# Two state-space layers as one chunk stream, and a rewritten expert stage

**Profile.** One profiled execution on the slowest core, in us unless ns is written; L12 is line 12 of the kernel. 1 busy time (PEld: TensorE's weight loads), 2 busy tenths in 40 slices (PEclk: granted clock), 3 DMA queues, 4 the chain that ended last, 5 costly groups with the idle time before them and its releaser, 6 DMA issues. The chain is left out here.

```text
span 2958.6 us, 33324 instructions
## 1 busy us (share of the span) xinstructions
PE 2478.5 (84%) x8804; PEld 1532.0 (52%) x8804; DVE 2103.6 (71%) x3013; ACT 1636.5 (55%) x3709; POOL 1836.4 (62%) x941
## 2 busy tenths in 40 slices
PE   2799999999999998478999999999999865119993
PEld 1455555555555554255555555555655435116662
DVE  1688888888888889338888888888888864671113
ACT  4666666666676765166667666666667611003220
POOL 0477777777777777317777777777777750015661
PEclk9899999999999999789999999999999985559996
DMA  6266677767667666416676766677776666204454
GB/s 195 54 123 129 127 134 140 141 136 136 127 130 136 132 131 128 99 37 128 129 133 131 137 126 130 126 133 139 141 138 131 125 103 194 71 17 85 98 97 129
DMA packets 225791, 360.85 MB, mean 122 GB/s; under 512 B 14384, under 2 KB 138288, under 8 KB 225264
## 3 DMA queue, kind: packets, MB, share of 16 engines
q0 software_dynamic: 147536, 221.80, 46.5%
q1 hardware_dynamic: 74000, 133.55, 13.6%
q10 hardware_dynamic: 4128, 4.19, 0.5%
HBM read 132.48 MB, written 34.08 MB: 56 GB/s over the span
## 5 line engine op out<-in xcount | busy, mean ns | idle before, releaser
L968 POOL TENSOR_TENSOR da<-da,cb 128x1024 f32<-128x1024 f32 x512 | 1342.6, 2622 | 336.9 <-DVE first L885 275.2
L880 DVE TENSOR_TENSOR_SCAN da<-da,pv 128x512 f32<-128x512 f32 x1024 | 1194.0, 1208 | 17.7
L701 PE MATMUL pv<-mv,ut 128*128 128x512 f32 x2048 | 1019.1, 614 | 86.4 <-DVE da L880 85.2
L503 ACT ACTIVATE da<-dl,rate 128x256 f32<-128x256 f32 x2048 | 851.0, 496 | 78.6 <-PE pY L721 69.7
L701 PEld LDWEIGHTS pv<-mv,ut 128*128 128x128 f32 x2048 | 372.6, 192 | 460.2 <-DVE da L880 250.6
L721 PE MATMUL pY<-da,ident 128*128 128x256 f32 x1024 | 258.8, 398 | 49.2 <-DMA da<-da 49.2
L987 POOL DMA_DIRECT2D da<-da x128 | 164.6, 1286 | 205.0 <-DMA da<-da 198.2
L609 PE MATMUL pp<-xnT,w_in 128*128 128x256 f32 x1024 | 262.2, 403 | 3.7 <-ACT xnT L402 3.7
L609 PEld LDWEIGHTS pp<-xnT,w_in 128*128 128x128 f32 x1024 | 206.7, 204 | 105.3 <-issue 74.9
L874 DVE TENSOR_TENSOR pv<-pv,first 128x16 f32<-128x16 f32 x512 | 91.3, 178 | 228.9 <-PE pv L701 213.3
L721 PEld LDWEIGHTS pY<-da,ident 128*128 128x128 f32 x1024 | 203.8, 200 | 96.9 <-DMA da<-da 54.3
(11 more groups left out here) (154 smaller groups left out, 2770.4 us busy)
## 6 DMA issues: line engine op xcount, KB each, us to landing
da<-da POOLq DMA_DIRECT2D x128, 1024.0 KB, 8.3
cb<-c_rows SPq DMA_DIRECT2D x128, 512.0 KB, 3.9
da<-da POOLq DMA_DIRECT2D x128, 512.0 KB, 5.5
x_in<-seq SPq DMA_DIRECT2D x32, 256.0 KB, 2.8
xo<-seq SPq DMA_DIRECT2D x32, 256.0 KB, 3.0
seq<-xo SPq DMA_DIRECT2D x32, 256.0 KB, 3.4
w<-in_w SPq DMA_DIRECT2D x16, 512.0 KB, 5.8
da<-in_x ACTq DMA_DIRECT2D x2, 2048.0 KB, 21.5
```

Source lines behind the costliest of these rows:

```text
L503: ins_ = act.activation(da[et][:, :, n, :], dl[q][:, et, :].rearrange("p (b t) -> p b t", b=NB), ACT.Exp, scale=rate[:, et, n:n + 1])
L701: mm = pe.matmul(pv[u % 2][:, h * HN:(h + 1) * HN, :], ut[q][b][:, et * P:(et + 1) * P], mv[q][b][:, h * HN:(h + 1) * HN, :], start=True, ...
L880: dve.tensor_tensor_scan(a[:, to], a[:, to], v[:, to], 0.0, ALU.mult, ALU.add).then_inc(s["scan_done"], 1)
L968: pool.tensor_tensor(h, h, cb[:, b, :], ALU.mult).then_inc(s["p_done"], 1)
```

**Old kernel.**

- Time, median of 3 runs: 2959.85 us (2959.44 to 2966.75)
- Profiled execution: 2960.43 us, span 2958.6 us
- PE busy: 2478.5 us (84%)
- DVE busy: 2103.6 us (71%)
- POOL busy: 1836.4 us (62%)
- ACT busy: 1636.5 us (55%)
- Mean granted TensorE clock: 0.922

**Computes.**

```python
for i in range(2):                                   # the layers, D_INNER = 512, D_STATE = 16
    xn = x * rsqrt(mean(x * x, -1) + 1e-5) * norm_w[i]
    xb, z = split(xn @ in_w.T, 2)                    # 512 channels each
    xb = silu(causal_conv4(xb) + conv_b)
    delta_r, Bm, Cm = split(xb @ xp_w.T)             # 16, 16, 16
    delta = softplus(delta_r @ dtw.T + dtb)
    v = 0.6 * v + delta * Bm * xb                    # per token, 512 x 16
    h = exp(delta * -exp(a_log)) * h + v
    y = (h . Cm + dp * xb) * silu(z)
    x = x + y @ ow.T
x = layernorm(x0 + x)
probs = softmax(x @ choice_w.T)                      # 4096 x 8
G, I = top_k(probs.T, 1024)
out = scatter_add(I, G * (silu(x[I] @ w1) @ w2))     # per expert, 256 -> 512 -> 256
x = layernorm(x + out)
```

**Change tried.** In the layers: the loop over layers goes. One run of 32 chunks (front half once, drain once, two hardware loops of 12 chunks) covers both layers; the first layer-1 chunk follows the last layer-0 chunk in the same slots. `prm` and `rate` exist once per layer; `w_in` (in two halves), `w_xp`/`w_dt`, `w_out`, `wdiag` and `skip` are overwritten once layer 0's last reader is done, in chunks NC-2 to NC+1. 1/RMS is made per chunk: Square with a sum two chunks ahead, then exp(-0.5 ln(...)), in place of Square of the stored result and one Sqrt and reciprocal for all tokens. At the start only chunk 0 of x is loaded first; the copy of x into `seq` comes later, on GpSimd's queue, as do the carry constants.

In the expert stage: groups of four tiles, all of x and x2 resident in SBUF with every load queued at once, ScalarE applies the normalisation (scale and bias) in place of VectorE, the `total` table is written from SBUF, search rounds are unrolled with the digit shift off the chain, lists are made expert by expert with the later ones between the experts' matmuls, loops over experts are unrolled, and each function table of ScalarE is loaded ahead by a one-column activation.

```diff
-        def layers(eng, prologue, front, main, post, tail=2):
-            with eng.Fori(0, NL) as l:
-                prologue(l)
-                front(l * NC, 0, 0)
-                main(l * NC, 0, 0)
-                main(l * NC + 1, 1, 1)
-                with eng.Fori(0, (NC - 2 - tail) // 2) as i:
-                    for j in range(2):
-                        main(l * NC + 2 * i + 2 + j, 2 + j, 2 * i + 2 + j)
-                for c in range(NC - tail, NC):
-                    main(l * NC + c, c, c)
-                post(l * NC + NC - 1, NC - 1, NC - 1)
+        def chunks(prologue, front, main, post):
+            def steady(eng, start):
+                with eng.Fori(0, (NC - 4) // 2) as i:
+                    for j in range(2):
+                        main(2 * i + (start + j), start + j)
+            def run(eng):
+                prologue()
+                front(0, 0)
+                for c in (0, 1):
+                    main(c, c)
+                steady(eng, 2)
+                for c in range(NC - 2, NC + 2):
+                    main(c, c)
+                steady(eng, NC + 2)
+                for c in (GC - 2, GC - 1):
+                    main(c, c)
+                post(GC - 1, GC - 1)
...
+            def set_next_diag(g, c):
+                if c == NC - 2:
+                    act.wait_ge(s["proj_done"], job_conv(NC - 1, NC - 1, 1) + 1)
+                    set_diag(1)
+            def set_next_skip(g, c):
+                if c == NC:
+                    act.wait_ge(s["skip_done"], ET * NC)
+                    set_skip(1)
+            def square(g, c):
                 act.wait_ge(s["x_loaded"], 16 * (g + 1))
                 for j in range(TJ):
-                    i = act.activation(x_in[:, j, :], x_in[:, j, :], ACT.Copy,
-                                       scale=rstd[:, bass.ds(cc * TJ + j, 1)])
+                    i = act.activation(xnT[c % 2][:, j, :], x_in[:, j, :], ACT.Square,
+                                       accum_out=ssq[:, j:j + 1])
+                i.then_inc(s["sq_done"], 1)
+            def x_norm(g, c):
+                act.wait_ge(s["sq_done"], g + 1)
+                act.activation(ln_ssq[:], ssq[:], ACT.Ln, scale=1.0 / D, bias=eps_col[:, 0:1]
+                               ).then_inc(s["ln_ssq_done"], 1)
+                act.wait_ge(s["ln_ssq_done"], g + 1)
+                act.activation(rstd[:], ln_ssq[:], ACT.Exp, scale=-0.5).then_inc(s["rstd_done"], 1)
+                act.wait_ge(s["rstd_done"], g + 1)
+                for j in range(TJ):
+                    i = act.activation(x_in[:, j, :], x_in[:, j, :], ACT.Copy, scale=rstd[:, j:j + 1])
                 i.then_inc(s["xn_done"], 1)
...
                      ("own", z_silu(1)),
+                     ("pre", square),
                      ("front", xc_silu),
                      ("own", exp_ln),
                      ("own", exps(2, 8, N)),
                      ("pre", x_norm),
                      ("front", dbc_copy),
                      ("front", softplus_in),
-                     ("late", square),
+                     ("own", set_next_skip),
...
-GRP = 8
+GRP = 4
...
+            place_in_group(0)
+            place_in_slot(0)
+            for e in range(1, 4):
+                place_in_group(e)
+            choose(0)
+            place_in_slot(1)
+            for e in range(4, 7):
+                place_in_group(e)
+            choose(1)
+            place_in_slot(2)
+            place_in_group(7)
+            choose(2)
+            place_in_slot(3)
+            choose(3)
+            for e in range(NX):
+                weigh(e)
+                if e + 4 < NX:
+                    place_in_slot(e + 4)
+                    choose(e + 4)
...
+            make_list(0)
+            make_list(1)
+            for e in range(NX):
+                hidden(e)
+                if e == 0:
+                    make_list(2)
+                    make_list(3)
+                elif e + 3 < NX:
+                    make_list(e + 3)
+                result(e)
```

More of the change, by code:

```diff
@@ L41 @@
 NC = T // TC
+GC = NL * NC
 BT = 64
@@ L242, in _, with start_x, load_w_x, load_w_z @@
         def _(sp):
[L243 to L253, removed]
+            def start_x(c):
+                sp.dma_start(x_in[:], ins["x"][c * TC:(c + 1) * TC, :].rearrange(
+                    "(j p) d -> p j d", p=P)).then_inc(s["x_loaded"], 16)
+            def load_w_x(l):
+                sp.dma_start(w_in[:, :, 0:E], ins["w_in"][l, :, :, 0:E]).then_inc(s["w_x_loaded"], 16)
+            def load_w_z(l):
+                sp.dma_start(w_in[:, :, E:2 * E], ins["w_in"][l, :, :, E:2 * E]).then_inc(s["w_z_loaded"], 16)
+            def load_w_xp(l):
+                sp.dma_start(w_xp[:], ins["w_xp"][l]).then_inc(s["w_xp_loaded"], 16)
+                sp.dma_start(w_dt[:], ins["w_dt"][l]).then_inc(s["w_xp_loaded"], 16)
+            def load_w_out(l):
+                sp.dma_start(w_out[:], ins["w_out"][l]).then_inc(s["w_out_loaded"], 16)
+            def load_x(g, c):
                 if c:
@@ L294, in store_xo, with prologue @@
                     "(j p) d -> p j d", p=P), xo[:]).then_inc(s["xo_stored"], 16)
[L296 to L311, removed]
+            def prologue():
+                start_x(0)
+                load_w_x(0)
+                load_w_xp(0)
+                for l in range(NL):
+                    sp.dma_start(rate[l][:], ins["a_log"][l]).then_inc(s["rate_loaded"], 16)
+                sp.dma_start(tri[:], ins["tri"]).then_inc(s["const_loaded"], 16)
+                load_w_z(0)
+                load_w_out(0)
             items = [("front", store_c),
@@ L334, in post @@
[L334 to L343, removed]
+                    if f is load_c and c == NC - 2:
+                        sp.wait_ge(s["proj_done"], job_dt(NC - 1, 1) + 1)
+                        load_w_xp(1)
+                    if f is load_c and c == NC - 1:
+                        sp.wait_ge(s["proj_done"], job_z(NC - 1, NC - 1, 1) + 1)
+                        load_w_z(1)
@@ new lines, in main, with front, post @@
+                    if f is load_c and c == NC + 1:
+                        sp.wait_ge(s["out_done"], NC)
+                        load_w_out(1)
+                    if 0 <= c + d <= GC - 1:
+                        f(g + d, c + d)
+            def front(g, c):
+                sp.wait_ge(s["proj_done"], job_xt(0, 0) + 1)
+                start_x(1)
+                store_c(0, 0)
+                load_c(0, 0)
+                load_x(2, 2)
+            def post(g, c):
+                store_xo(g - 1, c - 1)
+                load_xo(g, c)
+                store_xo(g, c)
@@ L346, in _ @@
+            chunks(prologue, front, main, post)(sp)
+            sp.wait_ge(s["xo_stored"], 16 * GC)
         @block.scalar
         def _(act):
[L349 to L355, removed]
@@ L369, in prologue @@
[L369 to L378, removed]
+                                   scale=prm[l][:, P_DP + e:P_DP + e + 1]).then_inc(s["skip_set"], 1)
@@ new lines, in set_rates @@
+            def set_rates(g, c):
+                act.wait_ge(s["rate_loaded"], 16 * NL)
+                for l in range(NL):
+                    act.activation(rate[l][:], rate[l][:], ACT.Exp).then_inc(s["rate"], 1)
+                act.wait_ge(s["rate"], NL)
+            def set_next_diag(g, c):
+                if c == NC - 2:
+                    act.wait_ge(s["proj_done"], job_conv(NC - 1, NC - 1, 1) + 1)
[4 more added lines that the diff above has]
+                    set_skip(1)
@@ L486, in f @@
                     act.wait_ge(s["proj_done"], job_u(g, c, b) + 1)
-                    rows = BT if (b == 0 and c == 0) else BT + N
+                    rows = BT if b == 0 and starts_layer(c) else BT + N
                     act.activation(ut[q][b][0:rows, :], flat[j % 2][0:rows, :], ACT.Copy
@@ L637, in z_part, with f @@
             def z_part(i):
-                def f(g, c, cc):
+                def f(g, c):
+                    if i == 0 and starts_layer(c):
+                        pe.wait_ge(s["w_z_loaded"], 16 * (c // NC + 1))
                     slot = ring(job_z(g, c, i), job_z(0, c, i))
@@ L694, in v_unit @@
                 et, b = unit(u)
+                if u == 0 and c == 0:
+                    pe.wait_ge(s["carry_loaded"], 16 * (2 * NB))
+                    pe.wait_ge(s["padded"], 2 * NB)
+                if u == 0 and c == NC:
+                    pe.wait_ge(s["ut_zeroed"], 1)
                 if et == 0:
@@ L785, in main, with post @@
                         f()
-            def post(g, c, cc):
-                skip_term(2)(g, c, cc)
-                n_sum(2)(g, c, cc)
+                if c == NC + 1:
+                    pe.wait_ge(s["w_out_loaded"], 32)
+            def post(g, c):
+                skip_term(2)(g, c)
+                n_sum(2)(g, c)
                 for j in range(TJ):
-                    out_proj(j)(g - 1, c - 1, cc - 1)
-                skip_term(3)(g, c, cc)
```

(192 more changed lines are left out.)

549 lines of the change are left out of this document (255 added, 294 removed).

**After the run.** Change in run time: -6.6%.

The changed kernel takes 2769.61 us (median of 4 runs, 2766.07 to 2770.23), the kernel before 2962.68 us in the same comparison. The ratio is 0.9345 with a 95% interval of 0.9329 to 0.9362: 193 us less. The profiled execution took 2766.07 us, its span is 2764.3 us.

A forecast was written before the change was run, and what follows sets the result against it. Inside the layers TensorE was taken to set the pace (993.59 of 1050 us busy). Terms summed as 36 + 85 + 20 + 4 + 38 + 7 - 8 - 5 = 177 us, so 2960 - 177 = 2783 us, range 2752 to 2822.

The forecast's parts named there:

- The boundary: Between layer 0's last scans and layer 1's first carry step: the 95 us gap closes in one pipeline; 85 us off.
- The cost per chunk: In the layers: one Ln, one Exp and their waits added on ScalarE, 32 chunks; 5 us more in the sum.
- The strongest way to a slower kernel: ScalarE's ordered squares, Ln, Exp add 6.5 us per chunk, 208 us in all: 2986 us; slower by over 0.3%: 0.03.
- The start: First carry step, at 88.78 us behind loading and squaring all of x: with one chunk squared, 36 us less.
- Layer norm and logits: Expert stage, first input to the search's first count, 74 us: queued loads and ScalarE normalising take 20 us off.
- The search: Search rounds of the expert stage: one step less in each of 15 rounds, 4 us less.
- The lists: Before the first gather: only part of hot_val and hot_p is needed for expert 0; 38 us less with hot_g's share.
- The experts: Between the experts' matmuls: six lists move in at an estimated 1.3 us each, 8 us more.
- The tail: After the last scatter, some 43 us: with all its loads queued, an estimated 7 us less.

**Why the prediction was right, and where its terms were off.**

The forecast was 2783 us in a range of 2752 to 2822; 2769.61 us came, 193 us off the time before where 177 were summed. Direction and size held, and the largest term was the largest. How close the sum came is in part luck: counted over the whole span, the layers, the search, the experts and the tail came out 34.6 us better than forecast, the start, the layer norm with the drain before it and the lists 17.2 us worse.

The main cause of the gain is that one chunk stream now runs through both layers. Before, 95.2 us passed between the last scan of layer 0 and the first carry step of layer 1; now 0.55 us. With the stream cut there again, and all else kept, the kernel took 2844.3 us in place of 2769.6, so 75 of the 193 us hang on the drain and refill alone. In that kernel's gap of 78.0 us, 28.8 were the drain (the last work on chunks 14 and 15 after their scans) and 43.6 the refill (the front half of chunk 16 before its first scan). TensorE worked 14.9 us of the one and 25.8 of the other, VectorE 4.5 and 8.2. Of the other 17 us, 13 lay where the kernel before had its barrier with the weight loads, diagonals and 1/RMS of all tokens, which the in-place replacement and 1/RMS by chunk take away. With the old expert stage under the new layers the kernel took 2824.2 us: 136 us of the gain lie in the layers. The start, the search and the tail were not changed by themselves in a run; their shares are read from the two traces.

**The boundary, forecast at 85 us: mis-sized.** The step took 10 us off the 95 for the full front halves of layer 0's last chunks, the diagonals and the weight loads. That cost was real: chunk 15, the last of layer 0, took 69.7 us in place of 59.8, chunk 14 71.4 in place of 70.0. What the step left out is the other edge. The first chunk of a layer was slow (80.5 us for chunk 16), and in the stream it takes 68.9. With the stream cut it is slow again, and there VectorE waits 13.5 us for the first v behind TensorE's work for the next chunk, where it waits 2.0 us in the stream. The two edges cancel, and the whole gap counts. From the first carry step to the last scan the layers gained 104.4 us, against 80 forecast for the boundary and the cost per chunk together.

**The cost per chunk, forecast at 5 us in all: it didn't come.** ScalarE is 13.4 us busier in the same 1050 us, but the median chunk takes 69.1 us, before 69.5 us. TensorE sets the pace (999.88 of 1050 us busy) and ScalarE had room. The strongest way to a slower kernel, 6.5 us more per chunk because Square, Ln and Exp stand in order between what TensorE waits for, is refuted by the same number.

**The start, forecast at 36 us: 33.2 us.** The first carry step moved from 88.78 to 55.56 us. Right in mechanism; ScalarE waited until 9.77 us for the parameters before it could scale chunk 0.

**Layer norm and logits, forecast at 20 us: 11.0.** The stretch that was priced, from the first load of the layers' result to the first count of the search, took 74.2 us before and 63.2 after; from the last scan it is 12.2 us, from the last residual 14.9. Here the step failed that queued loads would end the serial order. They did for the loads, but ScalarE now holds the normalisation and the copies of TensorE's transposes in one queue. The timeline of the changed kernel, PE and ScalarE in two neighbouring groups:

```profile
2334.63 2.06 ACT L1205 ACTIVATE xs<-xs,nb,rs 128x256 f32<-128x256 f32 x4
...
2336.75 1.11 PE L1271 MATMUL pX<-ident,xs 128*128 128x128 f32 x4 [1.14 <-ACT xs L1205]
...
2340.35 0.60 ACT L1219 ACTIVATE xT<-pX 128x512 f32<-128x512 f32 x1 [1.86 <-PE pX L1271]
2340.84 2.06 ACT L1205 ACTIVATE xs<-xs,nb,rs 128x256 f32<-128x256 f32 x4
```

The next normalisation begins only behind the last copy, 6.21 us after the one before it; eight such groups make up most of the stretch. In a group TensorE waits 1.14 us for the normalised tokens and works the other 5.07, so the waits sum to some 9 us (an estimate, 8 times 1.14), which is the size of the miss. Two groups, 12.4 us, do what one group of eight tiles did in 13.7. The granted clock was 0.50 from 2320 to 2366 us, the lower level of 1.2 GHz, as in the same stage before the change; TensorE was busy 38.24 of these 46 us.

**The search, forecast at 4 us: 8.4.** The step counted one operation of a round, the digit shift, some 0.2 us, and missed that unrolling takes out the loop's own turn: before, 0.39 us stood between the last operation of a round and the first of the next, now none. A round takes 3.51 us in place of 4.08, 0.57 us less, and there are 15.

**The lists, forecast at 38 us: 31.4.** The mechanism, that only a part of the one-hot work stands before the first gather, was right: the first gather starts 26.8 us after the end of the search, before it was 67.2, and that is 40.4 us less. What failed is the silent assumption that the gathers would take 12.0 us as before. From the first gather to the first transpose it now takes 21.1 us, since GpSimd's gathers stand beside VectorE's one-hot comparisons (hot_p; the two gathers beside one take 4.39 and 4.76 us in place of 1, the four beside the products hot_val about 1.5). With VectorE idle there it took 11.7 us and the profiled span fell by 7.8 us. On this the Trainium skill, page "SBUF — State Buffer", section "Who interferes with whom", states that a VectorE instruction with two SBUF inputs contends with a GpSimd instruction that reads SBUF. The operands here are of that kind (hot_p has two SBUF inputs, a gather reads its token numbers from SBUF), and the trace agrees: a gather beside a hot_p of 4.42 us takes 4.4 to 4.8 us. That the two contend for a port is the page's; the runs show that the gather is late when hot_p runs beside it, while hot_p keeps its 4.42 us.

**The experts, forecast at 8 us more: 7.5 more.** The size is right, the make-up is not, so the hit is luck. A list costs 0.81 us, not 1.3, once the granted clock is at the upper level, and four of the six cost that. 5.3 us are one wait of expert 0: TensorE reaches the fourth list at 2491.2 us and waits until 2496.5 for its hot_p, which VectorE began only at 2491.95, after the third list. The second matmul layer behind that wait took 15.77 us, at a mean granted clock of 0.88, in place of 13.91 at the next expert. Against it stands what the step left out: before, a hardware loop ran over pairs of experts, and each of its three turns cost 1.3 us (31.2 us from one expert's first transpose to the next's in place of 29.9). Unrolled, they are gone.

**The tail, forecast at 7 us less: 12.3 less.** All of it lies behind the last scatter: from its landing to the end it was 43.0 us and is 30.6. The queued loads and the smaller groups shorten it. It was taken too small because the end was priced by the loads alone; 8 groups of 2.7 us each, of which ScalarE works 2.3, now follow the first load.

**What to carry to other kernels.**

Where a pipeline is drained and refilled between two equal stages, the price is the gap between the last scan of the one and the first step of the other (95.2 us here), and both edge chunks belong in the sum: the light one that becomes full and the slow one that becomes normal. Work added to an engine with room (here ScalarE at 68% of the stretch, beside TensorE at 95%) cost nothing in this kernel; the period of one chunk tells it at once. When work is pulled forward so that it runs beside a new partner, the durations read from the old trace no longer hold for that partner: look for what will run beside it.

**What the hardware showed that was not expected.**

GpSimd's indirect gathers, 0.95 to 1.1 us each with VectorE idle, took 4.39 and 4.76 us in the changed kernel, and 4.37 and 4.54 us in the one that keeps VectorE idle beside expert 0's gathers, while VectorE ran a comparison with two SBUF inputs of 4.42 us. Beside a product of 1.49 us, also with two SBUF inputs, they took about 1.5 us. The four slow ones ended 1.0, 0.8, 0.8 and 0.8 us after the VectorE operation they had met (2455.22 against 2454.25, 2465.73 against 2464.90, 2480.62 against 2479.80, 2489.86 against 2489.02), which is about one undisturbed gather later: they behaved as if they had waited for its end and then run. Little else was being transferred beside them: the window from 2425 to 2470 us of the changed kernel has a DMA share of 0.07.
